# Weighted sums of four graph layers: weights turned at once, denominators from a split one-pass product, written-out loops, rows fetched during the softmax

**Profile.** The page is one execution under the profiler, slowest core; times in us unless marked ns, Lnnn a source line. Parts: engine busy times, 40 slices in busy tenths (PEclk is TensorE's granted clock), DMA queues, the critical chain, the costliest instruction groups (busy, mean ns, idle before and its releaser), DMA issues. The chain is left out here.

```text
span 2473.2 us, 35574 instructions
## 1 busy us (share of the span) xinstructions
PE 1934.9 (78%) x7586; PEld 1154.5 (47%) x7599; DVE 1391.2 (56%) x3308; ACT 793.3 (32%) x1894; POOL 926.7 (37%) x939
## 2 busy tenths in 40 slices
PE   4590069779799798997859999999997598645594
PEld 2230023235345344444348888888885354323252
DVE  5866367556400465882267777777775574321365
ACT  0210024400211100651157777777775000201000
POOL 0188155167000374640025444544452000057471
PEclk9795579889899899998879999999999799855697
DMA  2110376267490474753144444444441660110472
GB/s 55 57 46 7 64 214 175 76 186 202 182 327 0 127 221 136 206 143 136 43 142 139 141 145 144 137 142 144 145 137 63 208 218 13 34 26 7 112 203 80
DMA packets 158791, 308.11 MB, mean 125 GB/s; under 512 B 52249, under 2 KB 70184, under 8 KB 158085
## 3 DMA queue, kind: packets, MB, share of 16 engines
q0 software_dynamic: 65392, 195.72, 27.1%
q1 hardware_dynamic: 89884, 107.82, 13.6%
q10 hardware_dynamic: 3449, 3.81, 0.6%
HBM read 245.58 MB, written 61.60 MB: 124 GB/s over the span
## 5 line engine op out<-in xcount | busy, mean ns | idle before, releaser
L1055 PE MATMUL psum<-gb,oh 128*128 128x512 f32 x504 | 280.6, 647 | 0.0
L755 POOL DMA_INDIRECT gb<-d_ts,srcI x168 | 161.4, 961 | 316.9 <-ACTq L1240 223.7
L1572 ACT ACTIVATE units<-psum,bkvc,gkvc 128x128 f32<-128x128 f32 x632 | 229.3, 473 | 1.0 <-PE psum L1530 1.0
L755 POOL DMA_INDIRECT sg<-d_tes,srcI x84 | 80.0, 953 | 307.0 <-POOLq L232 281.6
L1477 POOL DMA_INDIRECT d_lgd<-lg,oslot x79 | 79.6, 1008 | 254.0 <-DVE lg L1628 249.4
L1032 DVE TENSOR_TENSOR gb<-gb,wt 128x512 f32<-128x512 f32 x252 | 172.3, 684 | 0.2 <-issue 0.2
L1344 PE MATMUL psum<-msgs,marks 128*128 128x512 f32 x336 | 167.6, 623 | 3.5 <-DVE msgs L1305 2.5
L1030 DVE TENSOR_SCALAR oh<-lane,dloc 128x128 f32<-128x128 f32 x252 | 74.7, 296 | 151.5 <-PE psum L1055 98.8
L1473 POOL DMA_INDIRECT gkv<-d_tkv,osrc x79 | 76.9, 974 | 194.0 <-POOLq L1415 161.7
L1052 PEld LDWEIGHTS psum<-wt,oh 128*128 128x128 f32 x504 | 93.2, 194 | 116.5 <-issue 115.6
L1261 ACT ACTIVATE msgs<-t,srt 128x128 f32<-128x128 f32 x252 | 78.2, 389 | 201.8 <-DVE t L1289 190.9
(11 more groups left out here) (324 smaller groups left out, 4304.3 us busy)
## 6 DMA issues: line engine op xcount, KB each, us to landing
d_vd<-zeros SPq DMA_DIRECT2D x7, 3072.0 KB, 24.6
gb<-d_vd SPq DMA_DIRECT2D x21, 1024.0 KB, 5.4
W<-in_L_gnn_W SPq DMA_DIRECT2D x2, 4096.0 KB, 18.6
spread<-d_dlocd SPq DMA_DIRECT2D x6, 896.0 KB, 4.6
h3r<-d_h3d SPq DMA_DIRECT2D x84, 64.0 KB, 3.4
ea<-in_edge_attr SPq DMA_DIRECT2D x78, 64.0 KB, 1.8
Wqkv<-in_L_gnn_Wqkv SPq DMA_DIRECT2D x1, 3072.0 KB
d_h3d<-h SPq DMA_DIRECT2D x21, 128.0 KB
```

The lines of the kernel that those rows point to most:

```text
L755: g.indirect_dma_start(buf[:, t % ring, :], None, table[:, :], bass.IndirectOffsetOnAxis(ap=index[:, t:t + 1], axis=0)).then_inc(got[t % r ...
L1055: pe.matmul(e.acc[:, bass.ds(blk * D, D)], e.oh[:, u, :], e.gb2[:, u, :], start=False, stop=True, skip_group_check=True).then_inc(used, 1)
L1572: i = a.activation(e.units[:, (4 * k + c) * P:(4 * k + c + 1) * P], e.ps[3 + k][:, c * P:(c + 1) * P], ACT.Relu, scale=e.gkvc[:, 4 * k + c ...
```

**Starting point.**

| what | value |
| --- | --- |
| time, median of 3 runs | 2481.3 us (2474.86 to 2482.78) |
| profiled execution: time, span | 2474.9 us, 2473.2 us |
| TensorE, VectorE, ScalarE, GpSimd busy | 78%, 56%, 32%, 37% |
| layer 0: exponential starts, first gather, first mark matrix, first and last sum start | 500.81, 506.07, 513.47, 518.9, 628.7 us |
| layer 2: softmax load issued, store issued, first row load, first and last sum start | 1906.89, 1931.11, 1936.40, 1951.5, 2054.5 us |
| layer 3: first and last sum start | 2329.7, 2441.2 us |

**Reference program.**

```python
mx = jax.ops.segment_max(a, dst, num_segments=N)
e = jnp.exp(a - mx[dst])
s = jax.ops.segment_sum(e, dst, num_segments=N)
sa = e / s[dst]
msg = v[src] * sa[:, :, None]
agg = jax.ops.segment_sum(msg, dst, num_segments=N).reshape(N, D)
```

**Change tried.** The softmax becomes four functions that run inside the block of the weighted sums, so that gathers (or, in layer 2, the first three row loads) are issued ahead of it. The weights are loaded in 6 pieces (11 with 16 heads) and transposed 128 rows at a time, all before the sums. ScalarE copies them twice, as f32 and as the one-pass type F32R; VectorE subtracts to get the low part, also F32R; one product of the marks with high and low parts side by side replaces the f32 one for denominators. `divide_sums` adds the two parts. All loops of the passes are written out, and TensorE's block numbers are read one turn ahead. The body of the softmax is otherwise the same. In the diff, `segment_softmax` is cut to its frame:

```diff
 def segment_softmax(e, name, H, floor_zero, by_slot=False):

+    soft = Env()
     nc = e.nc
...
-    with nc.Block() as block:
-        @block.vector
-        def _(v):
...
+    def vector(v):
...
+    def tensor(pe):
...
+    def scalar(a):
...
+    def sync(sp):
...
+    soft.vector, soft.tensor, soft.scalar, soft.sync = vector, tensor, scalar, sync
+    soft.io, soft.ex = io, ex
+    return soft
...
-def weighted_sums(e, name, H, table, prefetch=()):
-
+def weighted_sums(e, name, H, table, soft, prefetch=()):
 
 
     DH = D // H
     nc = e.nc
+    TS = P // H
+    slots = [(k, k * TS, min((k + 1) * TS, NT)) for k in range(-(-NT // TS))]
+    banks = [slots[k:k + 4] for k in range(0, len(slots), 4)]
     got = RingRows(e) if table is not None else [e.sem(f"{name}_got{r}") for r in range(RT)]
-    used, rowin, wts = e.sem(f"{name}_used"), e.sem(f"{name}_rowin"), e.sem(f"{name}_weights")
+    used, rowin, wts, low = (e.sem(f"{name}_{f}") for f in ("used", "rowin", "weights", "low"))
     turned, oh, msg = e.sem(f"{name}_turned"), e.sem(f"{name}_marks"), e.sem(f"{name}_msgs")
+    wt = e.wt[:, 0:NT * H].rearrange("p (t h) -> p t h", h=H)
+    parts = e.wparts[:, 0:NT * 2 * H].rearrange("p (t k h) -> p t k h", k=2, h=H)
+
+    def arrived(t):
+        if table is not None:
+            return got.of_tile(t % RING, t // RING)
+        return got[t // U % RT], 16 * (t // RING) + 16
+
     with nc.Block() as block:
         if table is not None:
             @block.gpsimd
             def _(g):
                 gather_loop(g, e, name, e.srcI, table, e.gb0, msg, got.sems)
 
-            @block.sync
-            def _(sp):
-                for sem, tile, src in prefetch:
-                    sp.dma_start(tile, src).then_inc(sem, 16)
-        else:
-            @block.sync
-            def _(sp):
-                def turn(it, r, big):
-                    hold(sp, (msg, (it - RT + 1) * U))
-                    sp.dma_start(e.gb0[:, r * U:(r + 1) * U, :],
-                                 e.vd[bass.ds(it * (U * P), U * P), :].rearrange("(u p) n -> p u n", p=P)).then_inc(got[r], 16)
-
-                def loads():
-                    for sem, tile, src in prefetch:
-                        sp.dma_start(tile, src, allow_slow_non_contiguous=True).then_inc(sem, 16)
-                ring_turns(sp, turn, loads)
+        @block.sync
+        def _(sp):
+            def rows_of(it):
+                r = it % RT
+                if it >= RT:
+                    sp.wait_ge(msg, (it - RT + 1) * U)
+                sp.dma_start(e.gb0[:, r * U:(r + 1) * U, :],
+                             e.vd[it * U * P:(it + 1) * U * P, :].rearrange("(u p) n -> p u n", p=P)).then_inc(got[r], 16)
+
+            if table is None:
+                for it in range(RT):
+                    rows_of(it)
+            soft.sync(sp)
+            for k, a, b in slots:
+                sp.dma_start(e.wrows[0:(b - a) * H, k, :],
+                             e.rowd2[0:H, a * P:b * P].rearrange("h (t l) -> t h l", l=P)).then_inc(rowin, 16)
+            for sem, tile, src in prefetch:
+                sp.dma_start(tile, src, allow_slow_non_contiguous=True).then_inc(sem, 16)
+            if table is None:
+                for it in range(RT, NI):
+                    rows_of(it)
 
         @block.scalar
         def _(a):
-
-            def turn(it):
-                hold(a, (turned, it))
-                a.dma_start(e.rowb[0:H, :], e.rowd2[0:H, bass.ds(it * (U * P), U * P)]).then_inc(rowin, 16)
-                hold(a, (turned, it + 1))
-                a.activation(e.wt[:, bass.ds(it * U, U), 0:H], e.ps[7][:, 0:U * H].rearrange("p (u h) -> p u h", u=U),
-                             ACT.Copy).then_inc(wts, 1)
-            turns(a, NI, turn)
+            soft.scalar(a)
+            for n, group in enumerate(banks):
+                first, last = group[0][1], group[-1][2]
+                a.wait_ge(turned, n + 1)
+                ps = e.ps[5 + 2 * (n % 2)][:, 0:(last - first) * H].rearrange("p (t h) -> p t h", h=H)
+                a.activation(wt[:, first:last, :], ps, ACT.Copy).then_inc(wts, 1)
+                a.activation(parts[:, first:last, 0, :], ps, ACT.Copy).then_inc(wts, 1)
 
         @block.vector
         def _(v):
-            def turn(it, r, big):
-
-                hold(v, (wts, it + 1), *([(got[r], big * 16 + 16)] if table is None else []))
-                for u in range(U):
-
-                    hold(v, *([got.of_tile(r * U + u, big)] if table is not None else []), (used, it * U + (u + 1 - U)))
-                    v.tensor_scalar(e.oh[:, u, :], e.lane[:, :], e.dloc[:, bass.ds(it * U + u, 1)], None,
-                                    ALU.is_equal).then_inc(oh, 1)
+            soft.vector(v)
+            for n, group in enumerate(banks):
+                first, last = group[0][1], group[-1][2]
+                v.wait_ge(wts, 2 * n + 2)
+                v.tensor_tensor(parts[:, first:last, 1, :], wt[:, first:last, :], parts[:, first:last, 0, :],
+                                ALU.subtract).then_inc(low, 1)
+                for t in range(first, last):
+                    u = t % U
+                    hold(v, arrived(t), (used, t + 1 - U))
+                    v.tensor_scalar(e.oh[:, u, :], e.lane[:, :], e.dloc[:, t:t + 1], None, ALU.is_equal).then_inc(oh, 1)
                     v.tensor_tensor(e.gb2[:, u, :].rearrange("p (h d) -> p h d", h=H),
-                                    e.gb0[:, r * U + u, :].rearrange("p (h d) -> p h d", h=H),
-                                    e.wt[:, bass.ds(it * U + u, 1), 0:H].rearrange("p a h -> p h a").to_broadcast([P, H, DH]),
+                                    e.gb0[:, t % RING, :].rearrange("p (h d) -> p h d", h=H),
+                                    wt[:, t:t + 1, :].rearrange("p a h -> p h a").to_broadcast([P, H, DH]),
                                     ALU.mult).then_inc(msg, 1)
-            ring_turns(v, turn)
 
         @block.tensor
         def _(pe):
-            for b in range(NB):
+            soft.tensor(pe)
+            for b in range(2, NB):
                 pe.matmul(e.acc[:, b * D:(b + 1) * D], e.zeros[:, 0:P], e.zeros[:, :], start=True, stop=True)
             pe.matmul(e.ps[6][:, :], e.zeros[:, 0:P], e.zeros[:, :], start=True, stop=True)
-            def weights(it):
-                hold(pe, (rowin, it * 16 + 16), (wts, it))
-                for u in range(U):
-                    i = pe.transpose(e.ps[7][:, u * H:(u + 1) * H], e.rowb[0:H, u * P:(u + 1) * P], e.ident[0:H, 0:H])
+            pe.wait_ge(soft.ex, 1)
+            for b in range(2):
+                pe.matmul(e.acc[:, b * D:(b + 1) * D], e.zeros[:, 0:P], e.zeros[:, :], start=True, stop=True)
+
+            def weights(n):
+                pe.wait_ge(rowin, 16 * len(slots))
+                if n >= 2:
+                    pe.wait_ge(wts, 2 * n - 2)
+                for q, (k, a, b) in enumerate(banks[n]):
+                    w = (b - a) * H
+                    i = pe.transpose(e.ps[5 + 2 * (n % 2)][:, q * P:q * P + w], e.wrows[0:w, k, :], e.ident[0:w, 0:w])
                 i.then_inc(turned, 1)
 
-            def sums(it):
-                for u, blk in enumerate(node_blocks(e, it * U, U)):
-                    hold(pe, (oh, it * U + (u + 1)), (msg, it * U + (u + 1)))
-                    pe.matmul(e.ps[6][:, bass.ds(blk * 16, H)], e.oh[:, u, :],
-                              e.wt[:, bass.ds(it * U + u, 1), 0:H].rearrange("p a h -> p (a h)"), start=False, stop=True,
-                              skip_group_check=True)
-                    pe.matmul(e.acc[:, bass.ds(blk * D, D)], e.oh[:, u, :], e.gb2[:, u, :], start=False, stop=True,
-                              skip_group_check=True).then_inc(used, 1)
-
-            def turn(it):
-                weights(it + 1)
-                sums(it)
-            weights(0)
-            turns(pe, NI - 1, turn)
-            sums(NI - 1)
+            def sums(t, blk, bank):
+                pe.wait_ge(low, bank + 1)
+                pe.wait_ge(oh, t + 1)
+                pe.matmul(e.ps[6][:, bass.ds(blk * 32, 2 * H)], e.oh[:, t % U, :],
+                          parts[:, t, :, :].rearrange("p k h -> p (k h)"), start=False, stop=True, skip_group_check=True)
+                pe.wait_ge(msg, t + 1)
+                pe.matmul(e.acc[:, bass.ds(blk * D, D)], e.oh[:, t % U, :].bitcast(F32), e.gb2[:, t % U, :], start=False,
+                          stop=True, skip_group_check=True).then_inc(used, 1)
+
+            ahead = node_blocks(e, 0, U)
+            for n in range(len(banks)):
+                weights(n)
+            bank_of = [n for n, group in enumerate(banks) for t in range(group[0][1], group[-1][2])]
+            for it in range(NI):
+                blks, ahead = ahead, node_blocks(e, (it + 1) * U, U) if it + 1 < NI else None
+                for u, blk in enumerate(blks):
+                    sums(it * U + u, blk, bank_of[it * U + u])
 
```

(108 more changed lines are left out.)

**Predicted.** After the change, gathers were to bound layers 0 and 3, and TensorE layer 2. 2481.3 - 32 (layers 0 and 3) - 10 (layer 2) + 1.5 (divisions) = 2441 us, 8 times in 10 between 2415 and 2462.

**Outcome.** The edit saved 1.1% of the run time.

| what | before | after |
| --- | --- | --- |
| time, median | 2480.5 us (4 runs) | 2452.2 us (4 runs, 2448.4 to 2457.5) |
| ratio | 1 | 0.9891, 95% interval 0.9864 to 0.9918 |
| profiled execution, span | 2473.2 us | 2455.7 us |
| the changed kernel once more, beside the experiments | 2481.0 us (7 runs) | 2448.6 us (4 runs), ratio 0.9878, 0.9857 to 0.9900; span of its profile 2442.3 us |

A forecast was written before the change was run, and what follows sets the result against it.

The forecast's parts named there:

- TensorE set the pace of all three passes, and would need 83 to 86 us: Weighted sums: TensorE sets the pace before; after the change it needs about 0.98 us a tile, 83 to 86 us a pass.
- Layers 0 and 3 would be held by their gathers: Layers 0 and 3 gather their rows, so can't follow TensorE that far; 72 gathers take 94 us from the first product.
- A gather would go on costing 1.00 us and 0.3 between two, so each pass ends 16 us earlier: Layers 0 and 3: a gather takes 1.3 us with its gap; each pass ends some 16 us earlier, 32 us in both.
- Layer 2 would lose up to 10 us at its start, by the 3 MB queued ahead of the softmax's load, and gain 10 net: Layer 2: TensorE gives back some 18 us, 3 MB queued first delays the softmax up to 10 us; 10 us gain counted.
- The divisions would cost 1.5 us: The divisions: they get longer by about 1.5 us in all.
- First products at the same time as before: Layers 0 and 3: first product starts about when it did; loading and turning all weights costs what first small turn and clearing did.
- the strongest way to slower: Softmax and passes: slowed transfers, slow instruction fetch, gathers of 1.6 us, 20 us more a pass, near 2495 us; slower 0.05.

**Why the prediction was right in direction and 11 us too low.**

The forecast was 2441 us, from 2415 to 2462, faster by 40 us; measured were 2452.2 us, 28 us faster, and 32 us in a repeat. The main cause of what was gained in every execution is TensorE's shorter turn in layer 2, where rows come by plain loads: first to last sum went from 103.0 to 83.0 us, and 12.3 us of it were left in the stage. The main cause of what was missing is that in layers 0 and 3 GpSimd's gathers are held up while VectorE multiplies with both inputs in SBUF. With the product's weights read from PSUM, and nothing else altered, gathers fell from 1.04 to 1.16 us on average to 0.95 and the kernel took 2431.6 us against 2448.6 us of the changed kernel beside it.

**TensorE set the pace of all three passes, and would need 83 to 86 us: right.** In all three passes of the kernel before VectorE waited for TensorE (32 to 33 us a pass) and nobody for rows; layer 2's 83.0 us after show what TensorE needs. With the denominator product alone put back to two passes, on twice the columns that it had before, layer 2 took 92.4 us, so of the 20 us the one-pass product gives some 9 and the dropped transposes and loops the rest.

**Layers 0 and 3 would be held by their gathers: right.** With two-pass denominators those layers changed by 0.5 and 1.5 us only, less than two executions of one program differ. After the change VectorE waited 32.1 us for gathered rows in layer 0; before, nobody waited for a gather.

**A gather would go on costing 1.00 us and 0.3 between two, so each pass ends 16 us earlier: this is the step that failed.** The 1.00 us was an average, not a cost of the instruction: 0.95 us where no product is under way, 1.19 to 1.25 us where one is. Before, 19 of 84 met one. After, 23 to 56 of 72 met one, the period rose from 1.31 and 1.32 to between 1.34 and 1.46 us, and the two stages, from the softmax's load to the last sum, gained 1.2 and 3.5 us in one trace, 5.2 and 11.9 us in another, not 16 each. Why they meet more often stays open; the traces show that VectorE is now released by the landing of rows (51 waits in layer 0, none before). With the weights in PSUM the stages were 15.3 and 18.3 us shorter than before (127.0 and 126.6 us against 142.2 and 144.9). So the count of gathers, their early start and TensorE's share had been reckoned rightly, and the term missing in these two layers was the meeting of the two engines. Taking it away gave 17.0 us, more than the 11 us of the miss. The other terms, 2.3 us more gained in layer 2 and 3.4 us more lost in the divisions, do not account for the difference; it is of the size by which executions of the kernel before differ (7.9 us). It was visible in the trace of before, as a tail up to 1.48 us above a median of 0.95. That the time still fell within the stated range is owed to the range's width and not to this step.

**Layer 2 would lose up to 10 us at its start, by the 3 MB queued ahead of the softmax's load, and gain 10 net: right.** In the changed kernel 3 MB of rows are issued ahead of that load. The softmax began 13.7 us after its stage's first issue and not 3.9. With the order of the two turned round it was 5.3, and the kernel took 2440.9 us, 7.7 us less. Net the stage gained 12.3 us, 20.0 in the sums less 7.7 at the start. The Trainium skill (DMA: Bandwidth & Descriptors, Queues, rings and completion order) states that on each DMA engine a queue's descriptors are consumed in ring order; the reordered run agrees.

**The divisions would cost 1.5 us: too small.** From the last sum's start to the first division product it was 4.9 us more over the three layers. Two more short VectorE instructions, and a third that now waits for them, are 0.8 to 0.9 us of it in each. In layers 0 and 3 VectorE's first instruction also started later behind the start of the last sum (2.1 and 2.2 us against 0.9); why was not tried.

**First products at the same time as before: nearly, and for the reason given.** Loading and turning all weights was to cost what the first small turn had. From the issue of the first load of weights to VectorE's first product it took 8.5 us in layer 0 and 8.8 in layer 3, where it had taken 8.2 and 9.0. But this product came 29.9 and 30.4 us after the softmax's load was issued, and not 27.3 and 28.8, as what lies ahead of it got slower: 0.9 and 0.3 us up to the exponential, and 1.5 us in each layer from the issue of the softmax's store to that load of weights, beside which early gathers now run. With the gathers held back until the store had landed this stretch took 3.3 and 3.2 us and not 5.3 and 5.4. TensorE's own first sum came earlier than before all the same, 30.8 us after the softmax's load and not 32.5 in layer 0, where it had first waited 3.5 us for the second turn's weights.

**Against the strongest way to slower:** slow transfers, slow instruction fetch and gathers at 1.6 us a step were to end near 2495 us; 20 us more in each of two passes make 2481 of it, and the other 14 were not itemised. Gathers did stretch, to 1.46 us a step and not the 1.6 us that were imagined, and the early gathers did slow the softmax's store, by 1.5 us. TensorE did not starve on the written-out instructions: in layer 2 it was busy 83.76 of 84.00 us.

**What to carry to other kernels.**

When one engine is freed and another is to set the pace, that engine's mean duration is no fixed price: look at its shortest, median and longest, and ask which other engine's instruction is under way where it is long. A VectorE product with both inputs in SBUF beside GpSimd's gathers cost 0.2 to 0.3 us on average each time they met. Where one operand already lay in PSUM, reading it there cost the product nothing and freed the gathers, 17 us of the kernel; and in layer 2 early fetches belonged behind the small load on which the stage waits, not ahead of it, which gave 7.7 us.

**What the runs showed of the hardware.**

- A gather that meets a running VectorE instruction with two SBUF inputs ends 0.75 to 0.83 us after that instruction's end, whether it is a product of 0.68 us or a scan of 1.55 us (gather of 2.08 us in layer 0, 2.24 in layer 3). Beside the mark matrix alone, a VectorE instruction with one SBUF tensor and a scalar for each lane, gathers keep 0.95 us (32 cases in the trace of before).
- Two executions of one program, of 2455.7 and 2442.3 us, differ mostly by this: 56 and 51 meetings in 72 gathers against 38 and 23, and 4.5 and 8.4 us more from first to last sum in the two layers, of 13.4 us in all. With the meetings harmless, four runs lay within 1.6 us (2430.6 to 2432.1), where four of the changed kernel lay within 9.1 us and four more within 10.3.
- The one-pass product with 32 columns saved 0.11 us a tile against two passes in layer 2, a quarter of the 0.43 us of a wide pass.
- The softmax's store in layers 0 and 3 was followed by the load that waits for its landing after 5.2 to 5.8 us when gathers ran beside it (five traces), and after 3.2 to 3.9 us when none did (two traces).
